# A graph network kernel: its 512-column products cut into two of 256, some tiles moved, and two of its waits dropped

### Which function is being tuned?

```python
x = relu(adj @ (x0 @ W1) + b1)          # per graph: adj 512x512, x0 512x256, W 256x256
x = relu(adj @ (x @ W2) + b2)
x = adj @ (x @ W3) + b3
y = x0 + x
out = (y - mean(y)) / sqrt(var(y) + 1e-5)    # over the 256 features
```

### What was edited?

Every matmul of 512 columns in `aggregate`, `dense1` and `hidden2` becomes two, for columns 0 to 255 and 256 to 511 of the same bank, each with its own weight load. The 960 matmuls of 512 columns (60 for each of 16 graphs) become 1,920 of 256. The wait between `dense1` and `support3` stays for the first step only, and the one after the last `hidden2` goes. The tiles `y`, `b1_col` and `b2_col` are allocated ahead of `x_hi`, `x_lo`, `axT_hi`, `axT_lo`, `s2_hi` and `s2_lo`, so that these six move up in SBUF by the three `y` tiles and 64 bytes.

```diff
@@ -86,15 +86,15 @@
         adjT_hi = [sb(f"adjT_hi{s}", [P, MT, N], F32R) for s in range(SLOTS)]
         adjT_lo = [sb(f"adjT_lo{s}", [P, MT, N], F32R) for s in range(SLOTS)]
         x_rows = [sb(f"x_rows{s}", [P, MT, F]) for s in range(SLOTS)]
+        y = [sb(f"y{s}", [P, MT, F]) for s in range(SLOTS)]
+        b1_col = sb("b1_col", [P, FT])
+        b2_col = sb("b2_col", [P, FT])
         x_hi = sb("x_hi", [P, MT, F], F32R)
         x_lo = sb("x_lo", [P, MT, F], F32R)
         axT_hi = sb("axT_hi", [P, FT, N], F32R)
         axT_lo = sb("axT_lo", [P, FT, N], F32R)
         s2_hi = sb("s2_hi", [P, MT, F], F32R)
         s2_lo = sb("s2_lo", [P, MT, F], F32R)
-        y = [sb(f"y{s}", [P, MT, F]) for s in range(SLOTS)]
-        b1_col = sb("b1_col", [P, FT])
-        b2_col = sb("b2_col", [P, FT])
         h1T_hi = sb("h1T_hi", [P, FT, N], F32R)
         h1T_lo = sb("h1T_lo", [P, FT, N], F32R)
         h2T_hi = sb("h2T_hi", [P, FT, N], F32R)
@@ -144,7 +144,7 @@
         x_biased = sem("x_biased")
         squares_turned = sem("squares_turned")
 
-        h1_near_end, h2_near_end = sem("h1_near_end"), sem("h2_near_end")
+        h1_near_end = sem("h1_near_end")
         turn_done = sem("turn_done")
         ax_done, h1_done, s2_done = sem("ax_done"), sem("h1_done"), sem("s2_done")
         h2_done, s3_done, y_done = sem("h2_done"), sem("s3_done"), sem("y_done")
@@ -315,6 +315,16 @@
 
         @block.tensor
         def _(pe):
+            def columns(half):
+                return slice(half * F, (half + 1) * F)
+
+            def two_halves(acc, st_hi, st_lo, mv_hi, mv_lo, start, stop, near_end=None):
+
+                three_passes(acc[:, columns(0)], st_hi, st_lo, mv_hi[:, columns(0)], mv_lo[:, columns(0)], start,
+                             False)
+                return three_passes(acc[:, columns(1)], st_hi, st_lo, mv_hi[:, columns(1)], mv_lo[:, columns(1)],
+                                    False, stop, near_end)
+
             def three_passes(acc, st_hi, st_lo, mv_hi, mv_lo, start, stop, near_end=None):
 
                 nc.tensor.matmul(acc, st_hi, mv_hi, start=start, stop=False)
@@ -351,15 +361,19 @@
                 pe.wait_ge(adjT_hi_ready, MT * c + k + 1)
                 if k < MT - 1:
                     for acc, (hi, lo) in zip(acc_a, x_k):
-                        nc.tensor.matmul(acc[:], hi, adjT_hi[s][:, k], start=k == 0, stop=False)
-                        nc.tensor.matmul(acc[:], lo, adjT_hi[s][:, k], start=False, stop=False)
+                        for half in range(2):
+                            mine = columns(half)
+                            nc.tensor.matmul(acc[:, mine], hi, adjT_hi[s][:, k, mine], start=k == half == 0,
+                                             stop=False)
+                            nc.tensor.matmul(acc[:, mine], lo, adjT_hi[s][:, k, mine], start=False, stop=False)
                     pe.wait_ge(adjT_lo_ready, MT * c + k + 1)
                     for acc, (hi, lo) in zip(acc_a, x_k):
-                        nc.tensor.matmul(acc[:], hi, adjT_lo[s][:, k], start=False, stop=False)
+                        for mine in (columns(0), columns(1)):
+                            nc.tensor.matmul(acc[:, mine], hi, adjT_lo[s][:, k, mine], start=False, stop=False)
                 else:
                     pe.wait_ge(adjT_lo_ready, MT * c + k + 1)
                     for acc, (hi, lo) in zip(acc_a, x_k):
-                        three_passes(acc[:], hi, lo, adjT_hi[s][:, k], adjT_lo[s][:, k], False, True
+                        two_halves(acc[:], hi, lo, adjT_hi[s][:, k], adjT_lo[s][:, k], False, True
                                      ).then_inc(ax_done, 1)
 
             def aggregate(r, u):
@@ -388,9 +402,9 @@
                     for k in range(FT):
                         if h == 0:
                             pe.wait_ge(ax_lo_ready, 2 * c + k + 1)
-                        mm = three_passes(acc_c[h][:], w_hi[:, 0, k, cols], w_lo[:, 0, k, cols],
-                                          axT_hi[:, k], axT_lo[:, k], k == 0, k == FT - 1,
-                                          h1_near_end if h == k == FT - 1 else None)
+                        mm = two_halves(acc_c[h][:], w_hi[:, 0, k, cols], w_lo[:, 0, k, cols],
+                                        axT_hi[:, k], axT_lo[:, k], k == 0, k == FT - 1,
+                                          h1_near_end if c == 1 and h == k == FT - 1 else None)
                     mm.then_inc(h1_done, 1)
 
             BY_K = [(m, k) for k in range(FT) for m in range(MT)]
@@ -418,15 +432,14 @@
                 pe.wait_ge(w_lo_ready, 3)
                 support(acc_a, h2T_hi, h2T_lo, 2, h2_lo_ready, s3_done, graph(r, u), order)
 
-            def hidden2(r, u, near_end=None):
+            def hidden2(r, u):
                 s, b = u % SLOTS, graph(r, u)
                 pe.wait_ge(s2_lo_ready, 2 * b + 2)
                 for h in range(FT):
                     cols = slice(h * P, (h + 1) * P)
                     for k in range(MT):
-                        mm = three_passes(acc_b[h][:], s2_hi[:, k, cols], s2_lo[:, k, cols],
-                                          adjT_hi[s][:, k], adjT_lo[s][:, k], k == 0, k == MT - 1,
-                                          near_end if h == FT - 1 and k == MT - 1 else None)
+                        mm = two_halves(acc_b[h][:], s2_hi[:, k, cols], s2_lo[:, k, cols],
+                                        adjT_hi[s][:, k], adjT_lo[s][:, k], k == 0, k == MT - 1)
                     mm.then_inc(h2_done, 1)
 
 
@@ -464,7 +477,8 @@
                 hidden2(r, u)
                 dense1(r, u + 1)
 
-                pe.wait_ge(h1_near_end, graph(r, u + 1) + 1)
+                if u == 0:
+                    pe.wait_ge(h1_near_end, 1)
                 support3(r, u, BY_K)
                 support2(r, u + 1)
                 output(r, u, HALF_PARTS)
@@ -489,12 +503,10 @@
             aggregate(0, B - 1)
             hidden2(0, B - 2)
             dense1(0, B - 1)
-            pe.wait_ge(h1_near_end, B)
             support3(0, B - 2, BY_K)
             support2(0, B - 1)
             output(0, B - 2, HALF_PARTS[:1])
-            hidden2(0, B - 1, h2_near_end)
-            pe.wait_ge(h2_near_end, 1)
+            hidden2(0, B - 1)
             output(0, B - 2, HALF_PARTS[1:])
             support3(0, B - 1, BY_BANK)
             pe.wait_ge(y_added, 2 * (B - 1))
```

### What does the profiler show before the change?

One profiled execution on the slowest core, in us unless ns is written; L12 is line 12 of the kernel. 1 busy time (PEld: TensorE's weight loads), 2 busy tenths in 40 slices (PEclk: granted clock), 3 DMA queues, 4 the chain that ended last, 5 costly groups with the idle time before them and its releaser, 6 DMA issues.

```text
span 412.2 us, 6884 instructions
## 1 busy us (share of the span) xinstructions
PE 404.0 (98%) x2535; PEld 359.4 (87%) x2535; DVE 311.3 (76%) x649; ACT 181.5 (44%) x301; POOL 102.2 (25%) x77
## 2 busy tenths in 40 slices
PE   8999999999999999999999999999999999999994
PEld 5788989898898988989898898989989898898984
DVE  2765887969788796978969788795978869787545
ACT  2646264362624517173362725527163461725343
POOL 2221212323023232212323022232302323124012
PEclk9999999999999999999999999999999999999998
DMA  7994054170623618053270714517053260201003
GB/s 233 206 178 72 2 140 65 53 153 27 144 36 109 96 51 153 1 148 56 67 138 27 161 18 121 84 51 150 29 123 59 95 110 30 72 2 51 2 2 103
DMA packets 137352, 35.24 MB, mean 85 GB/s; under 512 B 117104, under 2 KB 136816, under 8 KB 137328
## 3 DMA queue, kind: packets, MB, share of 16 engines
q1 hardware_dynamic: 137184, 34.74, 38.7%
q10 hardware_dynamic: 144, 0.13, 0.1%
HBM read 26.48 MB, written 8.39 MB: 85 GB/s over the span
## 4 chain that ended last, share of the span: by engine, by line
PE 96%; DVE 2%; DMA 1%; issue 0%; SPq 0%; POOL 0%; DVEq 0%
PE acc_b L320 11%; PE acc_b L324 11%; PE acc_b L321 11%; PE acc_c L320 10%; PE acc_c L321 10%; PE acc_c L324 10%; PE acc_a L320 5%; PE acc_a L355 5%; PE acc_a L354 5%; PE acc_a L358 5%; PE acc_a L324 5%; PE acc_a L321 5%; DMA adj_raw<-in_adj 1%; DVE stats L701 0%; PE turned L344 0%; DVE y L699 0%
## 5 line engine op out<-in xcount | busy, mean ns | idle before, releaser
L263 POOL TENSOR_TENSOR x_lo<-x_rows,x_hi 128x1024 fp32r<-128x1024 f32 x15 | 36.1, 2409 | 156.2 <-DVE x_hi L661 156.2
L320 PE MATMUL acc_c<-s_hi,adjT_hi 128*128 128x256 f32 x248 | 68.7, 277 | 0.3 <-DVE s_lo L634 0.3
L321 PE MATMUL acc_c<-s_lo,adjT_hi 128*128 128x256 f32 x248 | 68.5, 276 | 0.0
L324 PE MATMUL acc_c<-s_hi,adjT_lo 128*128 128x256 f32 x248 | 68.5, 276 | 0.0
L520 ACT ACTIVATE axT_hi<-acc_a 128x512 fp32r<-128x512 f32 x32 | 19.2, 599 | 104.9 <-PE acc_a L324 103.6
L513 ACT ACTIVATE adjT_hi<-turned 128x512 fp32r<-128x512 f32 x62 | 36.8, 600 | 53.9 <-DVE turned L617 49.4
L278 POOL TENSOR_TENSOR rstd<-var_eps,minus_half 128x2 f32<-128x2 f32 x30 | 22.3, 743 | 135.0 <-DVE var_eps L689 135.0
L715 DVE TENSOR_SCALAR y<-y,mean,rstd 128x256 f32<-128x256 f32 x56 | 50.3, 939 | 4.1 <-POOL rstd L278 3.3
L321 PE MATMUL acc_b<-adjT_lo,s_hi 128*128 128x512 f32 x128 | 49.8, 389 | 0.0
L320 PE MATMUL acc_b<-adjT_hi,s_hi 128*128 128x512 f32 x128 | 49.8, 389 | 0.0
L324 PE MATMUL acc_b<-adjT_hi,s_lo 128*128 128x512 f32 x128 | 49.8, 389 | 0.0
(11 more groups left out here) (90 smaller groups left out, 976.8 us busy)
## 6 DMA issues: line engine op xcount, KB each, us to landing
adj_raw<-in_adj SPq DMA_DIRECT2D x60, 256.0 KB, 4.8
out_y<-y SPq DMA_DIRECT2D x31, 256.0 KB, 2.2
x_rows<-in_x SPq DMA_DIRECT2D x15, 512.0 KB, 3.6
adj_raw<-in_adj SPq DMA_DIRECT2D x1, 1024.0 KB, 8.1
w_raw<-in_W SPq DMA_DIRECT2D x3, 256.0 KB, 5.7
x_rows<-in_x SPq DMA_DIRECT2D x4, 128.0 KB, 4.2
b_rows<-in_b SPq DMA_DIRECT2D x1, 512.0 KB, 11.2
out_y<-y ACTq DMA_DIRECT2D x1, 128.0 KB, 2.7
```

The costliest lines, as they stand in the source:

```text
L263: nc.gpsimd.tensor_tensor(x_lo[:], x_rows[s][:], x_hi[:].bitcast(F32), ALU.subtract).then_inc(x_lo_ready, 1)
L320: nc.tensor.matmul(acc, st_hi, mv_hi, start=start, stop=False)
L321: mm = nc.tensor.matmul(acc, st_hi, mv_lo, start=False, stop=False)
L324: return nc.tensor.matmul(acc, st_lo, mv_hi, start=False, stop=stop)
```

### What were the times without the change?

| what | value |
|---|---|
| median time of 3 runs | 412.76 us (412.48 to 414.68) |
| profiled execution, own time | 414.0 us |
| its span in the trace | 412.2 us |
| TensorE matmuls busy | 404.0 us (98% of the span), 2535 matmuls |
| TensorE weight loads busy | 359.4 us (87%), 2535 loads |
| VectorE, ScalarE, GpSimd busy | 311.3 us, 181.5 us, 102.2 us |
| granted TensorE clock | 0.997 of full speed |

### What was expected?

The prediction took TensorE's matmul starts to set the end: 412.76 us, 0 for halving and for moved tiles, less 1.5 for dropped waits, gave 411.3; another tenth or two from mixed-width transitions made it 411.2 us, range 409.9 to 413.4.

### What happened to the run time?

Run time went up by 1.3%.

| kernel | median us | runs |
|---|---|---|
| before | 412.69 | 412.48 to 414.68, 4 runs |
| changed | 418.14 | 417.90 to 418.86, 4 runs |

The ratio is 1.013, with a 95% interval of 1.0111 to 1.0149. The profiled execution took 417.9 us, its span in the trace 416.1 us.

What follows compares the result with a forecast made beforehand.

Steps and rivals of the forecast that it cites:

- That TensorE sets the end: Whole kernel: 96% of the chain of waits is TensorE's matmuls, so only distances or gaps between their starts move the time.
- Two halves take what one whole takes: Halved stages: 960 splits cost 0 us, at 0.113 us per narrow matmul (support3) against 0.226 us per wide one (dense1).
- A dropped hold gives 0.10 us: Between dense1 and support3 and near the end: 15 dropped waits save 0.10 us each, 1.5 us less.
- The moved tiles count nothing: Tiles moved in SBUF: they change no amount of work, so nothing was counted for them.
- The way to slower that the prediction named: Halves at 0.118 us without the holds' pauses: 1,920 x 0.005 = 9.6 us more, less 1.5, about 421 us; slower: 0.18.
- its three: Chances for the whole kernel: faster by over 0.5% (under 410.7 us) 0.36, within 0.5% 0.46, slower 0.18.

### Why was the prediction wrong?

Here "narrow" and "wide" are matmuls of 256 and of 512 columns, and a "hold" is TensorE's wait for its own last matmul but one, as the kernel before has it between `dense1` and `support3` and behind the last `hidden2`. Narrow matmuls start 0.113 us apart at the fast pace and 0.118 to 0.120 us apart at the slack one. A step is the time from one `aggregate` to the next.

The prediction was 411.2 us, with 409.9 to 413.4 as its range; measured were 418.14 us against 412.69.

**The main cause: the halved stages run at a looser pace.** In the changed kernel the 120 matmuls that a step now has in `aggregate`, `hidden2` and `dense1` start 0.118 us apart (14.15 us), where the prediction took the 0.113 us that it had read from `support3`. That is 0.52 us a step over the 13.63 us of the 60 wide ones of the kernel before. Less 0.09 us, since `support3` to `output` now take 10.89 us without the hold instead of 10.98, a step takes 25.04 us instead of 24.61. The 14 steps took 5.66 us more in the two traces, and the part behind them 0.34 us. It is no matter of clock, as the profile's row for a middle step shows (busy time of each engine and instructions, then granted clock, DMA share and GB/s; the changed kernel):

```profile
170.50:195.53 25.03, 25.03 (x218) 25.03 (x217) 19.76 (x42) 10.90 (x18) 6.14 (x4) 1.00 0.40 85
```

and the same step before:

```profile
170.38:194.99 24.61, 24.61 (x158) 22.07 (x157) 19.80 (x42) 10.92 (x18) 6.16 (x4) 1.00 0.40 86
```

The granted clock is 1.00, 2.4 GHz, in both, and VectorE, ScalarE, GpSimd and DMA do the same work.

**That TensorE sets the end** held: 94% of the chain after, 96% before.

**"Two halves take what one whole takes" is the step that failed.** It is true at one of two paces. A 512-column matmul takes 0.227 us in a stream of its kind; behind a narrow stretch the first five distances in `aggregate` are 0.229 to 0.235 us, and from the sixth on they are 0.226 or 0.227 again. Two of 256 columns take 0.227 us at the fast pace, which the changed kernel's first step has (96 starts in 10.88 us), and 0.236 us at the slack pace, which the halved stages of all later steps have. The prediction had the slack pace before it, in the `output` products behind the last `hidden2` of the kernel before (22 starts in 2.59 us), and priced all halves by the fast rows of `support3`, with the slack pace as a rival only. In the changed kernel the pace goes with what ran ahead and not with the stage: the same `output` is fast behind `support2` and slack behind a slack `hidden2`. Halving alone, with holds and tile places of before, took 432.6 us, 20 us more. The Trainium skill, page "TensorE: Matmul & The Clock Gate", section "Back-to-back issue gap", gives isolated warm matmuls of 256 columns 262 cycles and those of 512 columns 518. By it two halves would take 6 cycles more, an estimate of 2.5 ns a product and 2.4 us for 960; the traces, which have streams and no isolated matmuls, show 0 ns more at the fast pace and 9 ns more at the slack one, so they agree with the estimate at neither pace.

**"A dropped hold gives 0.10 us" had the wrong sign for the kernel that it was read from.** With 15 of the 16 holds dropped and nothing else changed, so with everything wide, the kernel took 417.9 us, 5.4 us more than before. The delay of 0.10 us at the hold is real, but with the hold `support3`, `support2` and `output` have the fast pace: 10.98 us for these with it, 11.32 us without. In the changed kernel the sign is as predicted: with the holds back it took 422.2 us, 4.1 us more, of which the steps show 0.20 us each, 2.8 us. There `support3` becomes fast by itself, so the hold only costs, and behind a narrow matmul it costs twice what it does behind a wide one, 0.20 us against 0.10.

**"The moved tiles count nothing" was wrong by 11.7 us.** With them put back and the rest of the change left in, the kernel took 429.9 us, and every stage from the second step on was slack. The 64 bytes suffice: with only the two bias columns ahead of the six tiles, a step took 25.03 us, as in the changed kernel, against 25.71 us with all back.

| matmuls of these stages | six tiles | holds | us |
|---|---|---|---|
| wide | old place | all | 412.7 |
| wide | old place | first step only | 417.9 |
| narrow | old place | all | 432.6 |
| narrow | old place | first step only | 429.9 |
| narrow | 64 bytes on | all | 422.2 |
| narrow | 64 bytes on | first step only (the change) | 418.1 |

A wide kernel with the moved tiles was not run. So the change is a loss of 20 us by the halving, of which the other two edits together give back 14.5 us. The effects in this table do not add up: the holds save 5.4 us in the wide kernel and cost 2.7 and 4.1 us in the narrow ones.

**The way to slower that the prediction named**, halves at the slack pace for 421 us, was what came, but its ground was wrong: the halves were to be slack because the pauses of the holds were missing. With the holds back `aggregate` was still slack, and the rows that gave the slack pace stand right behind a hold themselves. Its 421 us also came out too high: it counted 0.005 us for each of 1,920 halves, while the steps show 0.52 / 120 = 0.0043 us, and the 120 of the first step lose nothing. The chance that it gave to a slower kernel, 0.18, was the smallest of its three.

**How the pace is carried, as far as the runs show.** In the kernels with halved matmuls and the six tiles 64 bytes on, two boundaries turn the pace over, fast to slack and slack to fast: `output` to what follows (`aggregate`, the last `hidden2`, the last `support3`, or six extra products of the kind of `support3` put there), and `dense1` to `support3`. All other boundaries of these kernels keep it. A hold on one of the two boundaries makes the stages behind it fast. So the changed kernel alternates, 120 slack and 96 fast; with a hold behind `output` the sides are exchanged (13.71 us for the 120, 11.42 us for the 96, 419.9 us in all); with both holds everything is fast, but each costs 0.24 us here and the time is 417.5 us. The last was forecast from this rule, 24.92 us a step, and measured 24.96. What in TensorE holds the pace, and why 64 bytes matter, is open. Going by the order and sizes of the tiles, the six tiles lay before the move at the same offset in 2 KB as the tiles of adj and of the weights with which they are multiplied, and after it 64 bytes further, as `h1T`, `h2T` and `s3` do. The stages with equal offsets ran at 0.120 us when narrow; that the offset is the reason was only argued. Nor was the rule valid at the old places. With halving alone, and so a hold in every step, `support3` to `output` were slack (11.42 us), also in the first step, where the kernel with only the tiles put back, which has a hold in its first step as well, took 11.01 us for them. And in the kernel before the hold behind the last `hidden2` left `output` at 0.118 us.

### What carries over to other kernels?

Read the pace of a matmul stream from many starts and in more than one place, and ask what came ahead wherever two stretches of one shape differ; a difference of 0.005 us in 0.113 was 1.3% of this kernel. The wide matmuls here were back at their pace after five products, the narrow ones kept the slack pace for 120, so don't halve on the ground that one narrow stretch is as fast. A wait that looks like a pure delay, and tile places that change no work, are to be tried one by one before they are priced.

### What was unexpected in the hardware?

- 256-column float32r matmuls, each with a weight load of 128 columns, run in three steady paces at the same granted clock of 1.00: 0.113, 0.118 and 0.120 us between starts, and each was held for 96 or more matmuls.
- With a TensorE wait for its own last matmul but one, the next 96 matmuls of the wide kernel ran at 0.113 us instead of 0.118. The wait costs 0.10 us behind a 512-column matmul and 0.20 to 0.24 us behind a 256-column one. It did not help everywhere: in the halved kernel with the old tile places the 96 stayed at 0.118 us.
- Moving six operand tiles by 64 bytes took a narrow kernel from 429.9 us to 418.1 us (419.9 us in the run with these 64 bytes alone, whose profiled step is the same).
